# Layer 1 gather of a graph kernel: five groups of sixteen from the table in SBUF, one over three tiles in every second batch

**Trace summary.** How to read it: one execution, slowest core, us unless ns; L and a number is a source line. 1 busy time by engine, 2 the same in 40 slices (tenths; PEclk the granted TensorE clock), 3 DMA queues, 4 the chain that set the end, 5 groups by cost and what they waited for, 6 DMA issues and landing times. The chain is left out here.

```text
span 5774.1 us, 116956 instructions
## 1 busy us (share of the span) xinstructions
PE 3918.2 (68%) x18163; PEld 3020.5 (52%) x18164; DVE 4047.7 (70%) x10788; ACT 2680.9 (46%) x7855; POOL 3120.4 (54%) x2979
## 2 busy tenths in 40 slices
PE   0244212989998999966986777777777777259990
PEld 0233112666666666765874555555555555246660
DVE  7999986777777777763447777777777777543338
ACT  6645433333333333332442666666666666313331
POOL 2423444777777777753221777777777776242220
PEclk9855555999999999977997999999999999569995
DMA  5000001344434334333446444444444443633346
GB/s 104 6 17 18 6 0 54 116 114 116 112 113 111 112 111 113 108 107 105 116 103 199 121 118 120 120 117 120 120 117 120 118 120 102 220 119 92 93 93 185
DMA packets 414833, 602.75 MB, mean 104 GB/s; under 512 B 110757, under 2 KB 319577, under 8 KB 414265
## 3 DMA queue, kind: packets, MB, share of 16 engines
q0 software_dynamic: 135312, 372.43, 22.3%
q1 hardware_dynamic: 262328, 206.80, 15.1%
q10 hardware_dynamic: 16976, 21.50, 1.1%
HBM read 505.90 MB, written 97.45 MB: 104 GB/s over the span
## 5 line engine op out<-in xcount | busy, mean ns | idle before, releaser
L2348 POOL DMA_INDIRECT X<-table,g_place x1248 | 1254.8, 1005 | 477.0 <-issue 274.7
L1040 POOL DMA_INDIRECT b_rows<-table,b_place x1144 | 1106.2, 967 | 408.9 <-issue 337.8
L2550 PE MATMUL ps<-X 128*128 128x258 f32 x3328 | 864.7, 392 | 497.7 <-ACT X L2495 370.2
L2495 ACT ACTIVATE X<-X,g_e 128x129 f32<-128x129 f32 x3328 | 1015.2, 391 | 0.1
L1195 PE MATMUL ps<-b_rows,b_spot 128*128 128x256 f32 x3328 | 899.0, 395 | 102.1 <-DVE X L1067 91.6
L2550 PEld LDWEIGHTS ps<-X 128*128 128x128 f32 x3328 | 578.8, 189 | 686.3 <-issue 602.9
L2424 DVE TENSOR_TENSOR acc<-acc,ps 128x258 f32 x1664 | 703.2, 423 | 285.7 <-issue 152.6
L1067 DVE TENSOR_TENSOR X<-X,ps 128x256 f32 x1664 | 699.2, 420 | 265.6 <-PE ps L1195 112.6
L1889 PE MATMUL ps<-m_W,e_hT 128*128 x2616 | 766.0, 423 | 7.5 <-DVE e_z L1828 6.2
L1195 PEld LDWEIGHTS ps<-b_rows,b_spot 128*128 128x128 f32 x3328 | 609.7, 194 | 306.5 <-issue 233.5
L1132 ACT ACTIVATE b_rows<-ps,first_w 128x256 f32<-128x256 f32 x520 | 246.3, 474 | 939.3 <-PE ps L1175 932.3
(11 more groups left out here) (302 smaller groups left out, 5134.9 us busy)
## 6 DMA issues: line engine op xcount, KB each, us to landing
e_xb<-dram_sent SPq DMA_DIRECT2D x218, 129.0 KB
c_yr<-dram_back SPq DMA_DIRECT2D x98, 256.0 KB, 3.1
X<-table,g_place POOLq DMA_INDIRECT x1248
g_src_rows<-sorted_src SPq DMA_DIRECT2D x208, 96.0 KB
b_rows<-table,b_place POOLq DMA_INDIRECT x1144
b_near_rows<-near_rows SPq DMA_DIRECT2D x130, 128.0 KB
m_W<-in_L_ffn_w_dram ACTq DMA_DIRECT2D x2, 8192.0 KB
e_last_b<-in_L_ffn_b_dram SPq DMA_DIRECT2D x114, 128.0 KB, 4.7
```

Source lines behind the costliest of these rows:

```text
L1040: nc.gpsimd.indirect_dma_start(rows[:, n % SLOTS, k, :], None, dram["table0"][:, :], bass.IndirectOffsetOnAxis(place[:, j, k:k + 1], 0)).t ...
L2348: nc.gpsimd.indirect_dma_start(rows[:, q, k, :], None, dram["table1"][:, :], bass.IndirectOffsetOnAxis(place[:, q, k:k + 1], 0)).then_inc( ...
L2495: made = nc.scalar.activation(rows[:, q, k, h * HW:(h + 1) * HW], rows[:, q, k, h * HW:(h + 1) * HW], ACT.Copy, scale=e_[:, q, k, h:h + 1])
L2550: nc.tensor.matmul(bank[k % MAINS][:, 0:2 * HW], spot[:, q, k, :], rows[:, q, k, 0:2 * HW], start=True, stop=True).then_inc(summed, 1)
```

**Timings so far.**

| | us |
|---|---|
| median of 3 runs | 5771.47 (5767.92 to 5773.04) |
| profiled execution, its own time | 5776.24 |
| span of the profile | 5774.1 |
| PE busy | 3918.2 (68%) |
| DVE (VectorE) busy | 4047.7 (70%) |
| ACT (ScalarE) busy | 2680.9 (46%) |
| POOL (GpSimd) busy | 3120.4 (54%) |

**Reference program.**

```python
def _L1_gnn_ref(x, edge_index, W, b, a, n):
    src = edge_index[0]
    dst = edge_index[1]
    def head(Wh, bh, ah):
        h = x @ Wh.T + bh
        s_src = h @ ah[:D]
        s_dst = h @ ah[D:]
        score = s_src[src] + s_dst[dst]
        lrelu = jnp.where(score > 0, score, ALPHA * score)
        e = jnp.exp(-lrelu)
        row_sum = jax.ops.segment_sum(e, src, num_segments=n)
        num = jax.ops.segment_sum(e[:, None] * h[dst], src, num_segments=n)
        h_prime = num / row_sum[:, None]
        return jax.nn.elu(h_prime)
    outs = jax.vmap(head)(W, b, a)
    return jnp.moveaxis(outs, 0, 1).reshape(x.shape[0], H * D)
```

**Change tried.** Every second batch finds three groups in SBUF instead of two, the third over three tiles with three matmuls into a bank of its own (one of the two `pick` banks is given up), and gathers five rows from DRAM instead of six. VectorE compares for the third one-hot matrix, ScalarE copies its rows. At the stage's start VectorE puts the tile numbers into the order in which groups are worked on; then TensorE loads the eight of a batch in one call instead of two, and VectorE the sixteen of two batches in one call instead of four. The rating of the next batch moves from the third to fifth group to the first to third, and the comparison for `pick` from the second group to the third.

```diff
nc.vector.memset(bias[:, :], 1.0).then_inc(b_set, 1)
                 nc.vector.memset(c["ss"][:, NT, :], 0.0)
-                nc.vector.memset(T1[:, NT, :], 0.0)
+                nc.vector.memset(T1[:, NT:NT + 2, :], 0.0)
                 nc.vector.memset(WX[:, :, :], 0.0).then_inc(wx_set, 1)
...
     T1, iota, pidx, tid, near = c["T1"], c["iota"], c["pidx"], c["tid"], c["near"]
-    PICKS, SPLIT, MAINS = 2, 3, 4
+    PICKS, SPLIT, MAINS = 1, 3, 4
     OCT, RING = 8, 4
-    NEAR_OF, FAR_OF = 2, OCT - 2
-    HALF = RING // 2 * NEAR_OF
+    PAIR = 2
+    NEARS = [PAIR + (q + 1) % 2 for q in range(RING)]
+    FARS = [OCT - n for n in NEARS]
+    HALF = RING // 2 * PAIR
+    FAR_HALF = FARS[0] + FARS[1]
     AHEAD = 2
-    TURN_AT, RATE_AT, LIGHT_AT = 1, 2, 5
-    FIND_AFTER, COPY_AFTER = (1, 3), 1
+    TURN_AT, RATE_AT, LIGHT_AT = 2, 0, 5
+    FIND_AFTER, COPY_AFTER = (1, 3, 5), (1, 3)
     rounds = SLOTC // (OCT * RING)
-    assert rounds * OCT * RING == SLOTC and NEAR2 == rounds * RING * NEAR_OF
+    assert rounds * OCT * RING == SLOTC and NEAR2 == rounds * RING * PAIR and NEAR3 == rounds * RING // 2
     room = c["X"][:, :, :].rearrange("p t d -> p (t d)")
...
+    wide_rows = sb("wide_rows", [P, 2, P], U16)
     hot = sb("hot", [P, 2, 2, HALF, P], F32)
+    wide_hot = sb("wide_hot", [P, 2, 3, P], F32)
...
     pick_bank = [bank[MAINS + r][:, 0:OCT * SPLIT * 2] for r in range(PICKS)]
-    found_bank = [bank[MAINS + PICKS + r][:, 0:ROW1] for r in range(2)]
+    found_bank = [bank[MAINS + PICKS + r][:, 0:ROW1] for r in range(PAIR + 1)]
     found_pair = ps[:, (MAINS + PICKS) * 512:(MAINS + PICKS + 2) * 512].rearrange(
         "p (b n) -> p b n", n=512)[:, :, 0:ROW1]
     def near_at(i, q):
-        return i * (RING * NEAR_OF) + q * NEAR_OF
+        return i * (RING * PAIR) + q * PAIR
+    def wide_at(i, q):
+        return NEAR2 + (i * (RING // 2) + q // 2)
     def far_at(i, q):
-        return NEAR2 + (i * (RING * FAR_OF) + q * FAR_OF)
+        return NEAR + (i * (2 * FAR_HALF) + (q // 2 * FAR_HALF + q % 2 * FARS[0]))
     def column(i, q, k):
-        return near_at(i, q) + k if k < NEAR_OF else far_at(i, q) + (k - NEAR_OF)
-
-    def tiles_of(engine, row, i, q):
-        return (numbers(nc, engine, row, near_at(i, q), NEAR_OF, NT)
-                + numbers(nc, engine, row, far_at(i, q), FAR_OF, NT))
+        if k < PAIR:
+            return near_at(i, q) + k
+        return wide_at(i, q) if k < NEARS[q] else far_at(i, q) + (k - NEARS[q])
+    in_order = acc[0:1, :, :].rearrange("p t d -> p (t d)")[:, 0:SLOTC].bitcast(I32)
+    def tiles_of(engine, i, q, octs):
+        return numbers(nc, engine, tid, i * (RING * OCT) + q * OCT, octs * OCT, NT)
     def ahead(i, q, n):
...
                 sp.dma_start(near_rows[:, h, :], dram["near_rows"][bass.ds(near_at(i, 2 * h) * P, HALF * P)]
                              .rearrange("(o n) -> o n", o=1).to_broadcast([P, HALF * P])).then_inc(near_in[h], 16)
+                sp.dma_start(wide_rows[:, h, :], dram["near_rows"][bass.ds(wide_at(i, 2 * h) * P, P)]
+                             .rearrange("(o n) -> o n", o=1).to_broadcast([P, P])).then_inc(near_in[h], 16)
             for h in range(2):
...
                         sp.wait_ge(turned_ready, i * RING + (q + 1 - RING))
                         sp.sem_inc(turn, 1)
-                    for lo, n, at in ((0, NEAR_OF, near_at(i, q)), (NEAR_OF, FAR_OF, far_at(i, q))):
+                    for lo, n, at in ((0, PAIR, near_at(i, q)), (PAIR, NEARS[q] - PAIR, wide_at(i, q)),
+                                      (NEARS[q], FARS[q], far_at(i, q))):
+                        if n == 0:
+                            continue
                         sp.dma_start(src_rows[:, q, lo * P:(lo + n) * P],
...
                         sp.wait_ge(hot_ready, i * 4 + (q + 1))
                         sp.sem_inc(turn, 1)
+                        sp.wait_ge(wide_ready, i * 2 + (q // 2 + 1))
+                        sp.sem_inc(turn, 1)
                         load_near(i + 1, q // 2)
...
                 for q in range(RING):
                     pool.wait_ge(placed, i * RING + (q + 1))
-                    for k in range(NEAR_OF, OCT):
-
-                        if not first and k % 2 == 0:
-                            pool.wait_ge(summed, i * (RING * OCT) + (q - RING) * OCT + (k + 2))
+                    for k in range(NEARS[q], OCT):
+                        if not first and (k % 2 == 0 or k == NEARS[q]):
+                            pool.wait_ge(summed, i * (RING * OCT) + (q - RING) * OCT + (k // 2 * 2 + 2))
                             pool.sem_inc(turn, 1)
...
         @block.vector
         def _(dve):
+            by_half = in_order.rearrange("p (o q k) -> p o q k", q=2, k=OCT)
+            near_tids = tid[0:1, 0:NEAR2].rearrange("p (o q k) -> p o q k", q=2, k=PAIR)
+            far_tids = tid[0:1, NEAR:SLOTC].rearrange("p (o n) -> p o n", n=FAR_HALF)
+            nc.vector.tensor_copy(by_half[:, :, :, 0:PAIR], near_tids).then_inc(order_set, 1)
+            nc.vector.tensor_copy(by_half[:, :, 0, PAIR], tid[0:1, NEAR2:NEAR]).then_inc(order_set, 1)
+            nc.vector.tensor_copy(by_half[:, :, 0, NEARS[0]:OCT], far_tids[:, :, 0:FARS[0]]).then_inc(order_set, 1)
+            nc.vector.tensor_copy(by_half[:, :, 1, NEARS[1]:OCT],
+                                  far_tids[:, :, FARS[0]:FAR_HALF]).then_inc(order_set, 1)
+            dve.wait_ge(order_set, 4)
+            nc.vector.tensor_copy(tid[0:1, :], in_order).then_inc(order_set, 1)
+            dve.wait_ge(order_set, 5)
             splits = 0
...
             def light(i, h, t, first):
                 if t == 0:
-                    dve.wait_ge(near_in[h], i * 16 + 16)
+                    dve.wait_ge(near_in[h], i * 32 + 32)
                     if not first:
-                        dve.wait_ge(found, (i - 1) * (RING * NEAR_OF) + (h + 1) * HALF)
+                        dve.wait_ge(found, (i - 1) * (RING * PAIR) + (h + 1) * HALF)
                     dve.sem_inc(turn, 1)
                 nc.vector.tensor_scalar(hot[:, h, t, :, :].rearrange("p k n -> p (k n)"), near_rows[:, h, :],
                                         pidx[:, t:t + 1], None, ALU.is_equal).then_inc(hot_ready, 1)
+            def light_wide(i, h, first):
+                if not first:
+                    dve.wait_ge(wide_found, (i - 1) * 2 + (h + 1))
+                for t in range(3):
+                    last = nc.vector.tensor_scalar(wide_hot[:, h, t, :], wide_rows[:, h, :], pidx[:, t:t + 1], None,
+                                                   ALU.is_equal)
+                last.then_inc(wide_ready, 1)
             def turn_spots(i, q, first):
-                dve.wait_ge(src_in[q], i * 32 + 32)
+                dve.wait_ge(src_in[q], (i + 1) * (16 * (2 + (q + 1) % 2)))
                 if not first:
...
             def rate_sum(i, q):
                 dve.wait_ge(near_copied, i * RING + (q + 1))
-                dve.wait_ge(rows_in[q], (i + 1) * (16 * FAR_OF))
+                if NEARS[q] > PAIR:
+                    dve.wait_ge(wide_copied, i * 2 + (q // 2 + 1))
+                dve.wait_ge(rows_in[q], (i + 1) * (16 * FARS[q]))
                 dve.wait_ge(own_ready, i * RING + (q + 1))
...
                 for t in range(2):
                     light(0, h, t, True)
+                light_wide(0, h, True)
             for q in range(AHEAD):
...
                     rated = not last or q + 1 < RING
                     coming = not last or q + AHEAD < RING
-                    tiles = numbers(nc, mybir.EngineType.DVE, tid, near_at(i, q), NEAR_OF, NT)
+                    if q % 2 == 0:
+                        tiles = tiles_of(mybir.EngineType.DVE, i, q, 2)
                     if coming:
...
                         if k == RATE_AT + 2 and rated:
                             rate_leaky(*later)
+                        if coming:
+                            build(*further, k)
                         if k == RATE_AT and rated:
                             rate_own(*later)
-                        if coming:
-                            build(*further, k)
                         if k == RATE_AT + 1 and rated:
                             rate_sum(*later)
-                        if k == TURN_AT:
-                            if coming:
-                                turn_spots(*further, first and q + AHEAD < RING)
-                            tiles = tiles + numbers(nc, mybir.EngineType.DVE, tid, far_at(i, q), FAR_OF, NT)
+                        if k == TURN_AT and coming:
+                            turn_spots(*further, first and q + AHEAD < RING)
                         if k == LIGHT_AT and not last:
                             light(i + 1, q // 2, q % 2, False)
-                        add(i, q, k, tiles[k], first and q == 0)
+                        if k == LIGHT_AT + 1 and not last and q % 2 == 0:
+                            light_wide(i + 1, q // 2, False)
```

(60 more changed lines are left out.)

**Forecast.** It took TensorE, with its own register loads, as the bound: +0.58 us a batch over 208 batches is 121 us, plus 4 us for ordering, lowered to +105 us. It predicted 5876 us, range 5740 to 5965.

**Effect.** The kernel now needs 2.2% less time.

The kernel after takes 5641.99 us (median of 4 runs, 5636.57 to 5643.1), the kernel before 5771.53 us in the same comparison: ratio 0.9775, 95% interval 0.9759 to 0.979, 129.5 us faster. The prediction said 5876 us and slower.

What follows compares the result with a forecast made beforehand.

Steps and rivals of the forecast that it cites:

- That TensorE's own stops bound the batch: Layer 1 gather: TensorE's gaps of 0.97 us before a batch's first total and 1.67 us after the first find are its own register loads.
- That the wide find costs TensorE 0.78 us a batch: Layer 1 gather: a find over three tiles takes 1.56 us, every second batch, adding 0.78 us a batch on TensorE.
- That the single call saves 0.5 us a batch and the third near number costs 0.3 us: TensorE's register loads: eight numbers in one call save perhaps 0.5 us; the third near number's own call costs perhaps 0.3 us.
- a net of 0.2 us: TensorE's register loads, a batch: the 0.5 us saved by the single call less 0.3 us for the third near number.
- the same sum: TensorE's batch in the layer 1 gather: +0.78 - 0.5 + 0.3 = +0.58 us, times 208 batches.
- That VectorE's sixteen numbers at once make a harmful stop: VectorE's register loads: one longer stop for sixteen numbers can delay the adds and so TensorE's banks; no size given.
- That one gather less in two batches is 0.69 us off GpSimd's path, and no gain while TensorE bounds: Layer 1 gathers: one fewer every second batch takes 0.5 x 1.38 = 0.69 us a batch off GpSimd, with TensorE the bound.
- The 0.38 us that the prediction counted between two gathers: GpSimd's idle before each 1.00 us gather in layer 1; only the part waiting for slots was taken as slack.
- The other side that the prediction named: TensorE's gaps are mostly GpSimd and VectorE waits, shrinking below 0.7 us; batch falls 0.3 us: 5709 us; faster overall given 0.27.

**Why the prediction was wrong.**

The main cause of the 129.5 us is that the tile numbers are loaded faster. With the table ordered and the loads of both engines merged, and nothing else changed, the kernel took 5650.26 us against 5770.66 us, 120 us less. The wide group and the earlier rating, which give the change its name, are worth almost nothing here.

- **That TensorE's own stops bound the batch: right.** Making six of its eight numbers quicker to load, and VectorE's with them, took 0.30 us a batch off TensorE's stops between a find and a total (1.40 to 1.10 us); 208 times that is 62 us, and the kernel took 64.5 us less. Splitting TensorE's merged load again in the kernel after, and nothing else, cost 291 us (5932.91 against 5641.99 us). Moving the rating back cost nothing (5641.11 us).
- **That the wide find costs TensorE 0.78 us a batch: right.** A find over three tiles took 1.48 us once in two batches, 0.74 us a batch. TensorE's busy time grew from 5.94 to 6.69 us a batch, which agrees but doesn't show it: with the loads merged and no wide find it read 6.63 us as well, part of it waiting.
- **That the single call saves 0.5 us a batch and the third near number costs 0.3 us: this step failed.** It was an estimate from gaps, with no row of a load behind it, and it left a net of 0.2 us. TensorE's idle time fell by 1.41 us a batch (2.39 to 0.98 us), 1.27 us of it at the single call between a find and the next total (1.40 to 0.13 us). The third near number's load took 0.30 us once in two batches, in a stop that was 1.00 us before and is 0.2 to 0.3 us in one batch and 1.3 to 1.7 us in the next now, 0.86 us on average. So it was the 0.5 us that was too small. With 1.41 instead of 0.2 the same sum gives 0.75 - 1.41 = - 0.66 us a batch, - 137 us, against - 129.5 us measured. The net was mis-sized seven times over, and its size turned the sign.
- **Why it was so large.** The loads' durations stand on the engines' queues in the trace. Two numbers took 0.54 us, six took 0.82 us or 1.47 us by where they start, eight in one load 0.59 us. So, beside its near tiles' load of 0.54 us, TensorE loaded for 2.0 us (0.54 + 1.47) in one batch and 1.4 us in the next, and afterwards for 0.6 us, all of it while the find before it (1.04 us) still ran. The Trainium skill (DMA: Bandwidth & Descriptors, Latency and other measured facts) gives a floor of about 600 ns for such a load. The 0.54 and 0.59 us here lie close to it, but one number alone took 0.30 us, half of it, and the 1.47 us of six numbers is far above.
- **What of the gain is merging and what is the start.** With no load merged, but the table ordered so that the six numbers start at a multiple of 32 bytes, the kernel took 5706.48 us: 64.5 us gained from the start alone. Merging TensorE's eight on top gave 5653.34 us, 53 us more. Merging VectorE's sixteen as well gave 5650.26 us, no more than that as far as can be told: by then GpSimd's six gathers filled the batch of 7.78 us.
- **That VectorE's sixteen numbers at once make a harmful stop: wrong.** The load took 1.10 us once in two batches, in a stop of 1.1 or 1.5 us, where before VectorE stopped twice in every batch; its idle time fell from 1.99 to 1.17 us a batch. The kernel with both loads merged was not slower than the one with TensorE's alone merged and VectorE's six well placed (5650.26 and 5653.34 us).
- **That one gather less in two batches is 0.69 us off GpSimd's path, and no gain while TensorE bounds: right in kind.** The 0.38 us that the prediction counted between two gathers was 0.30 us of pause and the rest waiting, so that GpSimd could go down to 7.78 us a batch with six gathers, and with merged loads it did. The wide group frees GpSimd (in the kernel after, 148 of its 788 pauses are longer than 0.3 us again, up to 2.4 us) and gives TensorE more to do, so that the batch goes only from 7.78 to 7.67 us. The kernels without and with it took 5650.26 us and, with the rating put back, 5641.11 us; the intervals of the ratios overlap. That TensorE is then the next bound is argued from the 291 us above; no run tries the wide group with less work on TensorE.
- **The other side that the prediction named**, a shorter gap on TensorE and the batch following GpSimd down to 5709 us, had the gap between find and total right (0.1 to 0.2 us, under its 0.7 us), not the one ahead of the first total (up to 1.69 us). With the loads alone merged the batch did follow GpSimd down, but by 0.55 us and not 0.3. It took the gap for other engines' waits, where it was TensorE's own load.

Merging TensorE's load alone, with VectorE's six numbers left at a start 8 bytes beyond a multiple of 32, gained nothing (5778.45 us), and merging VectorE's alone with TensorE's six left there cost 83 us (5854.06 us). That is not evidence against the loads: the ordering had made the six that stayed split slow in every batch (1.41 us on VectorE, 1.46 to 1.48 us on TensorE). In the first of these VectorE's work and loads filled 8.22 of the 8.37 us of a batch. With those six at a multiple of 32 bytes, TensorE's merge gave its full gain (5653.34 us).

Open: why a load of six is slow from 8 bytes beyond a multiple of 16 was not tried; only starts at multiples of 8, 16 and 32 bytes occurred. Nor is it settled how much of TensorE's longer busy time is the granted clock and how much is waiting: 6.63 us a batch at 0.97 with both loads merged, and 7.23 us at 0.91 with TensorE's alone merged and VectorE's six slow, for matmuls that took 5.94 us at 1.00. No run held the clock fixed.

**What to carry to other kernels.**

Register loads are work of an in-order engine that no busy share shows: read their durations on the engine's queue before costing a change that moves them, and count both calls and starts. Put the numbers that one step needs side by side, at an aligned start, and load them in one call placed where earlier work still runs. When an experiment undoes one part of a layout, see what the layout does to the parts that stay: here half a change came out as no gain, or a loss, because it spoiled the other half's starts.

**What the runs showed of the hardware.**

- A load into registers from SBUF takes 0.30 us for one number, 0.54 us for two, 0.59 us for eight and 1.10 us for sixteen (eight and sixteen from a multiple of 32 bytes), but 1.41 to 1.47 us for six that start 8 bytes beyond a multiple of 16 bytes; from a multiple of 16 bytes the six take 0.82 us. It is much the same on TensorE's and VectorE's queue.
- Between two indirect gathers GpSimd pauses for 0.3 us even where nothing holds it: in 844 of 847 pauses with both loads merged and six gathers a batch. A gather of 0.99 us so costs it 1.3 us.
- With two loads a batch, the late rating and the wide comparisons together on VectorE, that engine stood still 6.4 to 8.4 us once in four batches, beside 126 packets (1.03 MB) of instruction traffic in 1,100 us; no other run had any there. It took 6250.14 us. The Trainium skill (Advanced Engine Details and Errata, ISA Cache) says that an engine other than TensorE keeps 32 KB of instructions in two lines of 256 each. That the loop had outgrown them fits the row; no run here varied the loop's length alone.
